# Ordering the expert tiles by batch, and moving the first batch's preparation into the expert loop

### Which function is being tuned?

```python
h = _L0_tok_ref(x, L0_tok_W)
h = h + _L0_attn_ref(_layernorm(h, axis=-1), ...)          # phase one, with the routing
h = h + _L0_ffn_ref(_layernorm(h, axis=-1), ...)           # phase two: 6 experts, 128 -> 512 -> 128, GELU
h = h + _L1_attn_ref(_layernorm(h, axis=-1), ...)          # phase three, per batch: q, k, v, softmax over queries
h = h + _L1_ffn_ref(_layernorm(h, axis=-1), ...)           # phase three: one of 16 experts per batch
```

### What was edited?

The tables now order the tiles in two parts: first, for each expert, the tiles that hold batch 0's rows (at most `NET0` = 9 tiles), then all other tiles. For this VectorE takes the counts after batch 0's last group, in phase one, and the tables at the end of phase one are twice as wide. The expert loop has new pieces behind its own work of certain tiles: SyncE loads batch 0's returned rows at tile 17, VectorE adds them and takes statistics at tiles 17 to 20, ACT computes the roots (with two table loads) at 21 and normalises at 23 and 24, TensorE transposes at 25 and 26 and makes the keys at 28 and 29, with the high and low parts written in between, and TensorE and VectorE fold the weights from tile 31. The buffers `ps_t` and `ps_y` go from two to one each, which makes room for `ps_f`. In phase one the two GpSimd passes that write the normalised tokens `xn` become four ACT activations. The preparation of batches 1 to 7 is unchanged.

```diff
+NET0 = (SEQ + E0 * (ET - 1)) // ET
 # phase one, gpsimd
-            if nx2:
-                pool.wait_ge(S["nm1"], n + 3)
-                need(pool, S["xnT_ps"], n + 2)
-                pool.tensor_tensor(xn[:, :, :], h_t, r1[:, :].unsqueeze(2)..., ALU.mult)
-                pool.wait_ge(S["xn"], 2 * (n + 2) + 1)
-                pool.tensor_tensor(xn[:, :, :], xn[:, :, :], nm1[:, :].unsqueeze(2)..., ALU.add)
 # phase one, scalar
+        def normal(n):
+            act.wait_ge(S["nm1"], n + 1)
+            need(act, S["xnT_ps"], n)
+            for c in range(GT):
+                i = n * GT + c
+                ins = act.activation(xn[:, c, :], h[:, i * P:(i + 1) * P], ACT.Identity,
+                                     scale=r1[:, c:c + 1], bias=nm1[:, c:c + 1])
+            ins.then_inc(S["xn"], 1)
 ...
                 act.activation(sg[:, :], e2[:, :], ACT.Exp, scale=-1.0).then_inc(S["sig"], 1)
+            if nx2 and cur:
+                normal(n + 2)
             if nx1:
                 act.wait_ge(S["kT_ps"], n + 2)
 # phase one, vector
+            if n == TPB // GT - 1:
+                first_tiles()
 ...
+        then(dve.tensor_tensor(past[:, :, :], tile_no[:, :].unsqueeze(2).to_broadcast([P, NET, 2 * E0]),
+                               ends[:, :].unsqueeze(1).to_broadcast([P, NET, 2 * E0]), ALU.is_ge))
 # phase two, sync
+            if j == BACK:
+                m.third.load_first(sp)
 # phase two, tensor
-                need(pe, S["y_sb"], j - 2)
+                need(pe, S["y_sb"], j - 1)
 ...
-        pe.wait_ge(S["w_aug"], 4)
-        pe.wait_ge(S["x_lo"], NET)
 ...
-        pe.wait_ge(r_done, 16 * 7)
-        pe.wait_ge(S["hid"], NET)
-        for i in range(4):
-            pe.matmul(ps_h[i // 2][...], m.ones[:, :], m.we[:, i * HS:(i + 1) * HS], ...)
+            if j in (TURN, TURN + 1):
+                m.third.turn_first(pe, j - TURN)
+            if j in (TURN + 3, TURN + 4):
+                m.third.keys_first(pe, j - TURN - 3)
+            if j in FOLDS:
+                i = j - FOLD
+                pe.wait_ge(r_done, 16 * 7)
+                m.third.free_first(pe, i % 2)
+                need(pe, S["we"], 2 * (i - 1))
+                pe.matmul(ps_f[i % 2][:, :], m.ones[:, :], m.we[:, i * HS:(i + 1) * HS], start=True, stop=True
+                          ).then_inc(S["col_ps"], 1)
 # phase two, scalar
+            if j == ADD + 4:
+                act.preload_act_table_set(LN_EXP)
+                m.third.roots_first(act)
+                act.preload_act_table_set("gelu_and_others")
+            if j in (ADD + 6, ADD + 7):
+                m.third.normal_first(act, j - ADD - 6)
+            if j in (TURN + 1, TURN + 2):
+                m.third.high_first(act, m.x_hi, "x_ps", "x_hi", j - TURN - 1)
 # phase two, vector
+            if j in (ADD, ADD + 2):
+                m.third.add_first(dve, (j - ADD) // 2)
+            if j in (ADD + 1, ADD + 3):
+                m.third.stats_first(dve, (j - ADD - 1) // 2)
+            if j == ADD + 5:
+                m.third.shift_first(dve)
+            if j in (TURN + 2, TURN + 3):
+                m.third.low_first(dve, m.x_lo, m.x_hi, "x_hi", "x_lo", j - TURN - 2)
 ...
+            if j - 1 in FOLDS:
+                dve.scalar_tensor_tensor(m.be[:, cols], m.be[:, cols], 1.0 / P, m.we[:, cols], ...)
+                dve.scalar_tensor_tensor(m.we[:, cols], ps_f[i % 2][:, :], -1.0 / P, m.be[:, cols], ...)
 # phase three, tensor
-        turn_x(0)
-        keys(0)
+        pe.wait_ge(m.S2["y_sb"], NET)
         for u in range(B + 1):
 # new functions of phase three, called in the loop
+    def returned(sp, tiles):
+        for i in range(m.NY):
+            sp.wait_ge(m.s_returned[i], 16 * (ET // P) * ((tiles - 1 - i) // m.NY + 1))
+    def load_first(sp):
+        returned(sp, NET0)
+        for hf in halves:
+            sp.dma_start(half(back[0], hf)..., yt_t[0][:, HT * hf:HT * hf + HT, :]).then_inc(back_ld0[hf], 16)
+    def add_first(dve, hf):
+        dve.wait_ge(back_ld0[hf], 16)
+        for q in range(HT * hf, HT * hf + HT):
+            ins = dve.scalar_tensor_tensor(tile(h, 0, q), back[0][:, q * P:(q + 1) * P], m.gate[:, q:q + 1],
+                                           tile(h, 0, q), ALU.mult, ALU.add)
+        ins.then_inc(S["h20"], 1)
```

More of the change, by code:

```diff
@@ L139, in tower @@
                 first = phase1(nc, ctx, ph1, m, t, cst, out)
+            first_batch(nc, ph3, m)
             with ExitStack() as ph2:
                 second = phase2(nc, ctx, ph2, m, t, cst, out)
-        with ExitStack() as ph3:
-            third = phase3(nc, ctx, ph3, m, t, cst, out)
+        third = phase3(nc, ctx, ph3, m, t, cst, out)
+        m.third = third
         with nc.Block() as block:
@@ L168, in _, with first_batch, sb @@
                     phase.vector(dve)
+def first_batch(nc, ph, m):
+    def sb(name, shape, dt=F32):
+        return ph.enter_context(nc.sbuf_tensor("p3_" + name, shape, dt, side="right"))
+    m.ps_f = [ph.enter_context(nc.psum_tensor(f"p3_ps_f{i}", [P, SEQ // 2], F32, side="right")) for i in (0, 1)]
+    m.back = [sb(f"back{i}", [P, SEQ]) for i in (0, 1)]
+    m.stat = sb("stat", [P, TPB, 6])
+    m.mv = sb("mv", [P, TPB, 2])
+    m.lv, m.rs, m.nm, m.nm1 = (sb(n, [P, TPB]) for n in ("lv", "rs", "nm", "nm1"))
+    m.xn = [sb(f"xn{i}", [P, TPB, P]) for i in (0, 1)]
+    m.x_hi, m.x_lo, m.k_hi, m.k_lo = ([sb(f"{n}{i}", [P, SEQ], F32R) for i in (0, 1)]
+                                      for n in ("x_hi", "x_lo", "k_hi", "k_lo"))
 def phase1(nc, ctx, ph, m, t, cst, out):
@@ L254, in phase1 @@
     n_tiles = sb("n_tiles", [P, E0])
[L255 to L258, removed]
+    first_i = sb("first_i", [P, E0], I32)
+    first_f = sb("first_f", [P, E0 + 1])
+    jump = sb("jump", [P, E0])
+    parts = sb("parts", [P, 2 * E0])
+    skip = sb("skip", [P, 2 * E0])
+    ends = sb("ends", [P, 2 * E0])
+    past = sb("past", [P, NET, 2 * E0])
+    skips = sb("skips", [P, NET, 2 * E0])
+    tile_p = sb("tile_p", [P, NET])
     tile_f = sb("tile_f", [P, NET])
@@ L659, in inverse @@
             act.wait_ge(S["r1"], 2 * n + 1)
-            need(act, S["xn"], 2 * n)
+            need(act, S["nm1"], n)
             act.activation(r1[:, :], lv1[:, :], ACT.Exp, scale=-0.5).then_inc(S["r1"], 1)
+        def normal(n):
[6 more added lines that the diff above has]
+            ins.then_inc(S["xn"], 1)
         def step(n):
-            nx2, nx1, p1, p2 = (valid(n + k) for k in (2, 1, -1, -2))
+            nx2, nx1, cur, p1, p2 = (valid(n + k) for k in (2, 1, 0, -1, -2))
             if p1:
@@ L718, in step @@
                 inverse(n + 2)
+            if nx2 and n < 0:
+                normal(n + 2)
             if p1:
@@ L754, in vector @@
     def vector(dve):
+        done = [0]
         dve.wait_ge(pos_done, 16)
@@ L808, in route, with then, first_tiles @@
                               ALU.is_equal).then_inc(S["route"], 1)
+        def then(ins):
+            done[0] += 1
+            ins.then_inc(m.s_tables, 1)
+            dve.wait_ge(m.s_tables, done[0])
+        def first_tiles():
+            dve.wait_ge(S["row"], 3 * (TPB // GT) - 1)
+            then(dve.tensor_tensor(n_f[:, :], m.next_row[:, :], region[:, :], ALU.subtract))
+            then(dve.tensor_scalar(n_i[:, :], n_f[:, :], float(ET - 1), None, ALU.add))
+            then(dve.tensor_scalar(first_i[:, :], n_i[:, :], ET.bit_length() - 1, None, ALU.logical_shift_right))
+            dve.memset(first_f[:, E0:E0 + 1], 0.0)
+            then(dve.tensor_copy(first_f[:, 0:E0], first_i[:, :]))
+            dve.tensor_copy(parts[:, 0:E0], first_f[:, 0:E0])
+            dve.tensor_scalar(jump[:, :], first_f[:, 1:E0 + 1], float(ET), float(CAP), ALU.mult, ALU.add)
+            then(dve.tensor_scalar(skip[:, 0:E0], first_f[:, 0:E0], -float(ET), float(CAP), ALU.mult, ALU.add))
+            then(dve.scalar_tensor_tensor(skip[:, E0 - 1:E0], first_f[:, 0:1], float(ET), skip[:, E0 - 1:E0],
+                                          ALU.mult, ALU.add))
+            then(dve.tensor_scalar(skip[:, E0 - 1:E0], skip[:, E0 - 1:E0], -float(E0 * CAP), None, ALU.add))
         def rows(n):
@@ L928, in vector @@
         then(dve.tensor_copy(n_tiles[:, :], n_tiles_i[:, :]))
[L929 to L935, removed]
+        dve.scalar_tensor_tensor(skip[:, E0:2 * E0], n_tiles[:, :], -float(ET), jump[:, :], ALU.mult, ALU.add)
+        then(dve.tensor_tensor(parts[:, E0:2 * E0], n_tiles[:, :], first_f[:, 0:E0], ALU.subtract))
+        then(dve.tensor_tensor_scan(ends[:, :], m.ones[:, 0:2 * E0], parts[:, :], 0.0, ALU.mult, ALU.add))
+        then(dve.tensor_tensor(past[:, :, :], tile_no[:, :].unsqueeze(2).to_broadcast([P, NET, 2 * E0]),
+                               ends[:, :].unsqueeze(1).to_broadcast([P, NET, 2 * E0]), ALU.is_ge))
+        dve.tensor_tensor(skips[:, :, :], past[:, :, :], skip[:, :].unsqueeze(1).to_broadcast([P, NET, 2 * E0]), ALU.mult)
```

(155 more changed lines are left out.)

63 lines of the change are left out of this document (18 added, 45 removed).

### What does the profiler show before the change?

One profiled execution on the slowest core, in us unless ns is written; L12 is line 12 of the kernel. 1 busy time (PEld: TensorE's weight loads), 2 busy tenths in 40 slices (PEclk: granted clock), 3 DMA queues, 4 the chain that ended last, 5 costly groups with the idle time before them and its releaser, 6 DMA issues.

```text
span 775.5 us, 15140 instructions
## 1 busy us (share of the span) xinstructions
PE 681.4 (88%) x5080; PEld 504.4 (65%) x5080; DVE 521.5 (67%) x1474; ACT 383.3 (49%) x788; POOL 312.7 (40%) x341
## 2 busy tenths in 40 slices
PE   2789989999999999529999997499999999999983
PEld 1556666666666666429999996266666666666652
DVE  3267777777777776554556554577797977978642
ACT  2445666666666665524434442453544535445332
POOL 2222554454554553334666665241442624414020
PEclk9999999999999999759999999699999999999996
DMA  8200000000000000043422221200022020000000
GB/s 222 92 5 5 18 19 18 18 18 19 20 23 16 19 19 19 14 106 102 147 78 79 77 80 61 83 28 1 0 55 55 0 55 2 26 28 2 27 28 27
DMA packets 51027, 33.15 MB, mean 43 GB/s; under 512 B 14468, under 2 KB 47480, under 8 KB 50712
## 3 DMA queue, kind: packets, MB, share of 16 engines
q1 hardware_dynamic: 45372, 22.35, 10.8%
q0 software_dynamic: 4416, 9.09, 3.3%
q10 hardware_dynamic: 1164, 0.76, 0.4%
HBM read 18.90 MB, written 14.72 MB: 43 GB/s over the span
## 4 chain that ended last, share of the span: by engine, by line
PE 74%; DVE 11%; POOL 5%; issue 4%; ACT 2%; DMA 2%; ACTq 0%; POOLq 0%; DVEq 0%; SPq 0%
PE p_ps_a L1384 14%; PE ps_y L1084 9%; PE p_ps_s L1371 4%; PE p_ps_r L478 4%; PE p_ps_s L1373 4%; PE p_ps_s L1372 4%; PE p_ps_s L467 3%; DVE p_prob L776 3%; PE ps_h L1074 2%; PE ps_h L1075 2%; PE p_ps_r L483 2%; PE ps_h L1076 2%; POOL p_xn L378 2%; PE p_ps_m L522 2%; PE p_ps_f L1449 2%
## 5 line engine op out<-in xcount | busy, mean ns | idle before, releaser
L1504 ACT ACTIVATE p_prob<-p_ps_s,p_top_n 128x1024 f32<-128x1024 f32 x64 | 71.4, 1116 | 123.8 <-DVE p_top_n L1575 123.8
L1384 PE MATMUL p_ps_a<-p_prob,p_xs 128*128 128x512 f32 x256 | 120.9, 595 | 0.4 <-DVE p_xs L1583 0.4
L1047 POOL DMA_INDIRECT yt_dram<-y_sb,to x74 | 72.3, 977 | 54.1 <-DVE y_sb L1177 38.2
L1575 DVE TENSOR_REDUCE p_top_n<-p_ps_s 128x1 f32<-128x1024 f32 x64 | 77.9, 1217 | 23.3 <-PE p_ps_s L1373 22.7
L776 DVE TENSOR_TENSOR p_prob<-p_ps_s,p_causal 128x1024 f32<-128x1024 f32 x64 | 77.9, 1218 | 13.2 <-PE p_ps_s L467 13.2
L352 POOL DMA_INDIRECT xs_dram<-p_send,p_row_i x64 | 62.9, 983 | 40.0 <-ACT p_send L744 18.8
L1084 PE MATMUL ps_y<-w,hid 128*128 x592 | 71.8, 275 | 0.0
L1371 PE MATMUL p_ps_s<-p_x_hi,p_k_hi 128*128 128x512 f32 x128 | 67.3, 526 | 2.7 <-DVE p_k_lo L1589 1.5
L1384 PEld LDWEIGHTS p_ps_a<-p_prob,p_xs 128*128 128x128 f32 x256 | 45.2, 190 | 36.7 <-issue 34.9
L1084 PEld LDWEIGHTS ps_y<-w,hid 128*128 128x128 f32 x592 | 69.0, 191 | 0.0
L1329 POOL TENSOR_TENSOR p_xn<-h,p_rs 128x512 f32<-128x512 f32 x14 | 14.3, 1041 | 119.3 <-DVE p_nm L1596 119.3
(11 more groups left out here) (235 smaller groups left out, 1637.3 us busy)
## 6 DMA issues: line engine op xcount, KB each, us to landing
xe<-xs_dram SPq DMA_DIRECT2D x37, 129.0 KB, 2.2
out<-p_o_sb SPq DMA_DIRECT2D x16, 256.0 KB, 2.3
back<-yt_dram SPq DMA_DIRECT2D x7, 512.0 KB, 4.3
w<-in_L_ffn_w SPq DMA_DIRECT2D x12, 256.0 KB, 5.3
yt_dram<-y_sb,to POOLq DMA_INDIRECT x74
xs_dram<-p_send,p_row_i POOLq DMA_INDIRECT x64, 2.4
we<-in_L_ffn_We SPq DMA_DIRECT2D x4, 256.0 KB
be<-in_L_ffn_be SPq DMA_DIRECT2D x1, 1024.0 KB
```

Source lines behind the costliest of these rows:

```text
L1047: pool.indirect_dma_start(out=m.yt_dram, in_=y_sb[(j - 1) % NY][:, s, :], in_offset=None, out_offset=bass.IndirectOffsetOnAxis(ap=to[(j - ...
L1384: mm = pe.matmul(half(ps_a, hf), xs[i][:, :], half(prob[i], hf), start=(kt == 0), stop=(kt == TPB - 1))
L1504: act.activation(prob[(8 * u + kt) % NP][:, :], ps_s[kt % 2][:, :], ACT.Exp, bias=top_n[:, kt:kt + 1], accum_out=sum_s[:, kt:kt + 1]).then ...
L1575: dve.tensor_reduce(top_n[:, kt:kt + 1], ps_s[kt % 2][:, :], AXX, ALU.max, negate=True).then_inc(S["top"], 1)
```

### What were the times without the change?

| what | value |
| --- | --- |
| time, median of 3 runs | 777.51 us (776.12 to 778.05) |
| profiled execution, its time and span | 777.31 us, span 775.5 us |
| TensorE matmul busy | 681.4 us, 88% |
| VectorE, ACT, GpSimd busy | 521.5, 383.3, 312.7 us |
| from 413 to 472 us (expert loop) | TensorE busy 59.00 of 59.00 us, VectorE 32.43, ACT 23.84, GpSimd 36.57 |
| one expert tile | 3.42 us (GELU starts at 400.62 and 404.04 us) |
| between the loop's last product and phase three, 476.00 to 499.87 us | TensorE busy 9.20 us, granted clock 0.71 |
| four 128x128 normalisations on ACT (L1517) | 1.65 us |
| four `bn_stats`, four 128x128 scale-and-adds on VectorE | 0.87 us, 1.14 us |
| GpSimd's add of a batch's rows to `h` (L1323) | 2.41 us |
| one table load on ACT (L1116) | 1.28 us |

### What did the forecast say?

TensorE was taken to set the expert loop's pace and then wait 23.8 us for a chain of everything else. Terms -12 + 6.8 + 2.5 + 1 - 5 = -6.7 us gave 770.8 us, range 763.5 to 777.

### Did it help?

The kernel now needs 1.4% less time.

| kernel | median | ratio to before, 95% interval |
| --- | --- | --- |
| before | 777.19 us (776.12 to 778.05) | |
| after | 766.27 us (765.65 to 767.31) | 0.9861 (0.9844 to 0.9879) |

What follows compares the result with a forecast made beforehand.

Steps and rivals of the forecast that it cites:

- The wait for batch 1: Behind the expert loop: VectorE would stall 9.3 us, asking at 5.1 us for batch 1's rows that are ready near 14.4.
- slow restart: After the stall for batch 1's rows, TensorE may run at half clock for a while: another 2 us.
- Moved TensorE work: In the expert loop: folds 3.6 us, eight transposes about 1.0, six key products 1.4, small products 0.8, together +6.8 us.
- Delays in the loop: In the expert loop: inserted VectorE and ACT pieces, with two table loads, would cost about +2.5 us.
- Tables and the count after batch 0: In phase one: longer tables and the mid-phase count would add +1 us.
- ACT's tokens: In phase one: ACT instead of GpSimd writes the tokens, saving about 0.35 us per group, -5 us in all.
- boundary: Between last expert product and first scores: the gap of 23.8 us would shrink to about 0.5, -23.3 us; net -12 us.
- the worst case: Whole kernel: tiles stall 0.7 us each, batch 1's wait lasts 5 us longer, ACT's tokens gain nothing: 785 us.

### Why was the prediction right?

The prediction gave 770.8 us with a range of 763.5 to 777; measured were 766.27 us. The direction and the main mechanism held, but the forecast gain of 6.7 us came out as 10.9, because nearly every term came out better than it was put. The gain has two parts that were measured by themselves: ACT writing phase one's tokens brought 6.4 us, and the tile order with batch 0's preparation and the folds in the expert loop brought 4.7. Point by point:

- **Main cause of the second part.** The change takes a serial stretch of 23.8 us between the last expert product and the first scores (weight folds, then batch 0's add, statistics, normalisation, transposes, keys, one engine after the other) and leaves 0.5 us of it: -23.3 us, as predicted. It pays 7.5 us of that back in the loop and 9.3 us in a new wait behind it. With GpSimd writing the tokens as before, so with these moves alone, the kernel took 772.74 us, 4.7 less.
- **The wait for batch 1.** The prediction saw it: VectorE, in order, reaches batch 1's statistics before its rows are back. It put 9.3 us on the stall and 2 on a slow restart of TensorE; the traces show 8.55 and 0.77, together 9.3. The restart was slow, as predicted: the granted clock was 0.50 and the first four products took 3.58 us instead of 1.88, but only 0.77 us of that reached batch 0's complete product. With batch 1's add left out, and with it the wait, the kernel took 758.11 us, 8.2 less than the kernel after, and from the first scores to that product 31.0 us, as before the change, instead of 40.3.
- **Moved TensorE work.** The prediction added +6.8 us to a loop in which TensorE has no idle time; measured were 6.1. The four folds took 3.44 us (3.6 predicted), transposes 0.87 (1.0), keys 1.41 (1.4); the small products took 0.34 where 0.8 was given.
- **Delays in the loop.** For pieces inserted on VectorE and ACT the prediction added +2.5 us; measured were 1.4. It took VectorE's idle time as 1.35 us a tile; the rows of the kernel before (VectorE busy 32.43 of 59.00 us, a tile every 3.42 us) give 1.54. That held nearly all the pieces. What shows is 0.4 us behind each of batch 0's two pieces of statistics, 0.3 for the table loads, and 0.5 for the last product waiting for the single `ps_y`; small differences at the loop's two ends take 0.2 of this back.
- **Tables and the count after batch 0.** Predicted +1 us; the step that failed is that the wider tables lie on the path. VectorE spends 1.5 us more on them at the end of phase one, but they are done at 332.31 us, while the last scatter is issued at 332.19 and its 0.97 us end at 333.16; the first load of a tile starts at 336.38. So that way goes over the last scatters. From the end of the routing (the cast to `end_i`) to the first expert product it took 13.04, 13.27 and 14.25 us in the traces of three kernels with narrow tables, and 13.28 to 14.27 in those of four with wide ones: no cost of the width stands out from that spread. The two groups of phase one with the mid-phase count took 36.10 us, 0.3 more than other pairs.
- **ACT's tokens: the step that missed most.** The prediction gave them 0.35 us a group, 5 us in all, by TensorE's earliest start alone. With this part alone the kernel took 771.03 us, 6.4 less, and a group became 0.49 us shorter. What was not in the sum is that GpSimd's passes also slowed VectorE's write of `act_T`, from 0.68 to 1.08 us, and so delayed the state and the mask product behind it. With ACT writing the tokens and two spare GpSimd passes beside them, whose result nobody reads, a pair of groups took 36.18 us instead of 35.83, and the kernel 772.90 us: 4.6 less than before, near the 5 that were predicted. The intervals of these two runs overlap, so the split rests on the traces. The Trainium skill, page GPSIMD Engine Reference, section Specifications, says that GpSimd shares its SBUF interfaces with VectorE and contends with VectorE's instructions in a two-port mode or with two SBUF inputs. The trace agrees: the instruction with two SBUF inputs lost 0.4 us beside the passes, and the one of the same size that reads PSUM and SBUF there lost nothing (684 ns with the passes, 685 without).
- **Not foreseen:** +1.4 us in the last stretch, where TensorE's granted clock fell to 0.50 for about 3.4 us; the last section tells more.

Put right, the terms read: boundary -23.3, wait +9.3, loop +6.1 and +1.4, mid-phase count +0.3, tokens and the rest of phase one -6.9, last batch +1.4. They add up to the -11.7 us between the two spans; that has to be so, as the stretches were cut out of these two traces, and it proves nothing by itself. Against the prediction that is 2.0 us better at the boundary, 0.7 and 1.1 in the loop, 0.7 for the tables, 1.9 for the tokens, and 1.4 worse in the last batch. No large miss was cancelled by another, but that almost all went one way was not foreseen. The time of the worst case was also added up wrongly: 8 us more for stalled tiles (15 tiles at 0.7 instead of 2.5), 5 for the wait and 5 for the tokens on top of 770.8 give 788.8 us, not 785; neither the forecast nor the range was worked out from it.

The prediction had two numbers that it did not put together: a stall of 9.3 us behind the loop, and 3.6 us of weight folds added to a loop with no free time. The folds were moved too far. Behind the loop there is now a wait that only the last rows' trip ends; with the folds put back there the kernel took 763.16 us, 3.1 less than the kernel after (14.6 us below the kernel before timed beside it, where the kernel after was 10.9 below).

### What carries over to other kernels?

When a serial stretch is moved under other work, ask what ran in its shadow: here the trip of the last rows to DRAM and back had been hidden by the preparation of batch 0, and it became the new end of the boundary, 13.6 us after the last product. Work that is still needed before such a wait ends is free inside it and costs its full length in a loop where the engine is always busy, so move out only what the next step waits for. And when a pass leaves GpSimd, look for VectorE instructions beside it that read two operands from SBUF: they may get faster as well.

### What did the runs show of the hardware that was not expected?

In the last batch TensorE waits for GpSimd's `xf` for 1.69 us and then 0.37 us, before and after the change. Stretches of the kernel before and of the kernel after, around that wait (length, busy time of PE, PEld, DVE, ACT, POOL, then the granted clock, DMA share, GB/s):

```profile
739.06:741.06 2.00, 0.31 (x4) 0.33 (x4) 1.58 (x3) 0.63 (x1) 2.00 (x3) 1.00 0.00 0
741.06:743.06 2.00, 1.62 (x10) 0.97 (x8) 0.45 (x2) 1.78 (x6) 0.56 (x1) 1.00 0.03 8
743.06:745.06 2.00, 2.00 (x8) 1.31 (x7) 0.45 (x2) 0.06 (x1) 0.00 (x0) 1.00 0.00 0
745.06:747.06 2.00, 2.00 (x7) 0.96 (x7) 1.23 (x1) 0.20 (x1) 0.00 (x0) 1.00 0.00 0
```

```profile
726.00:728.00 2.00, 0.35 (x3) 0.38 (x4) 1.58 (x3) 0.68 (x1) 2.00 (x3) 1.00 0.00 0
728.00:730.00 2.00, 1.63 (x9) 0.91 (x8) 0.45 (x2) 1.78 (x6) 0.51 (x1) 0.81 0.03 8
730.00:732.00 2.00, 2.00 (x5) 0.87 (x3) 0.45 (x2) 0.01 (x1) 0.00 (x0) 0.50 0.00 0
732.00:734.00 2.00, 2.00 (x8) 1.33 (x7) 0.00 (x0) 0.00 (x0) 0.00 (x0) 0.84 0.00 0
```

With the same work and the same idle time the granted clock stayed at 1.00 (2.4 GHz) in one kernel and fell to 0.50 (1.2 GHz) for about 3.4 us in the other (by the three rows from 728 us); from the first copy to `aT` of the last batch but one to that of the last batch it then took 32.08 us instead of 30.44, which accounts for the +1.4 us of the last stretch. It fell in the profiled execution of each of the four kernels with batch 0's preparation in the loop, and in none of the three with it behind the loop. Why these differ, and how often it falls in executions without a profile, stays open. The Trainium skill, page TensorE: Matmul & The Clock Gate, Part 1, says that the number of matmuls which a kernel runs at the lower clock at its start varies from run to run. With one profile of each kernel, no run here shows whether this place varies in the same way.

The clock was also at 0.50 when TensorE resumed behind the wait for batch 1, where its first four products took 3.58 us; four such products took 1.88 us at 483.13, before the wait. For all that, the wait of 8.55 us lengthened the stretch by only 0.77 us more.
